# Folding attention vectors into head weights: weight blocks as the stationary operand

## What was changed

Before, the 128 x 8 block of `a_cols` was the weights and 512 columns of the transposed head weights moved past it, in 16 matmuls; the result lay in 8 rows, was copied out by VectorE and turned by four transposes. After, each 128 x 128 block of the transposed head weights is the weights and the 8 columns of `a_cols` move past it, in 64 matmuls that add up in 32 columns of one bank, which is the layout the transposes produced. Copy, transposes and their two semaphores are gone; the rounding into `u_split` behind is unchanged.

```diff
-                    last = mm(u_rows_ps[0:2 * NH, :], a_cols[:, h, ot, :], wt_raw[:, h, ot, :],
-                              start=h == 0 and ot == 0, stop=h == NH - 1 and ot == OT - 1)
+                    for ft in range(FT):
+                        last = mm(u_ps[:, ft * 2 * NH:(ft + 1) * 2 * NH], wt_raw[:, h, ot, ft * P:(ft + 1) * P],
+                                  a_cols[:, h, ot, :], start=h == 0 and ot == 0 and ft == 0,
+                                  stop=h == NH - 1 and ot == OT - 1, skip_group_check=True)
             last.then_inc(folded, 1)
             pe.wait_ge(const_done, 1)
-            pe.wait_ge(u_rows_done, 1)
-            for ft in range(FT):
-                last = transpose(u_ps[:, ft * 2 * NH:(ft + 1) * 2 * NH], u_rows[0:2 * NH, ft * P:(ft + 1) * P],
-                                 ident[0:2 * NH, 0:2 * NH])
-            last.then_inc(u_ps_done, 1)
             pe.wait_ge(u_done, 1)
             logits_rows(0)
             logits_of(0)
...
             dve.wait_ge(folded, 1)
-            nc.vector.tensor_copy(u_rows[0:2 * NH, :], u_rows_ps[0:2 * NH, :]).then_inc(u_rows_done, 1)
-            dve.wait_ge(u_ps_done, 1)
             u_view = u_ps[:, 0:FT * 2 * NH].rearrange("p (f k) -> p f k", f=FT)
```

More of the change, by code:

```diff
@@ L113, in build @@
                 nc.sbuf_tensor("a_cols", [P, NH, OT, 2 * NH], F32) as a_cols, \
-                nc.sbuf_tensor("u_rows", [P, F], F32) as u_rows, \
+                nc.sbuf_tensor("unused_rows", [P, F], F32), \
                 nc.sbuf_tensor("x_t_first", [P, FT, CP, P], F32R) as x_t_first:
@@ L166, in build @@
         g_banks = h_ps + x_ps
-        u_rows_ps, u_ps = t_ps[0]
+        u_ps = t_ps[0][1]
         ot_ps, hid_ps, y_ps = x_ps[0], h_ps, t_ps[CHUNKS % 2]
@@ L181, in build @@
         u_hi_done = sem("u_hi_done")
-        folded, u_rows_done, u_ps_done, u_done = sem("folded"), sem("u_rows_done"), sem("u_ps_done"), sem("u_done")
+        folded, u_done = sem("folded"), sem("u_done")
         wo_hi_done, wo_lo_done = sem("wo_hi_done"), sem("wo_lo_done")
```

## The program it belongs to

```python
def _gat_heads(x, adj, W, a):
    O = W.shape[-1]
    Wh = jnp.einsum('bnf,hfo->bhno', x, W)
    f1 = jnp.einsum('bhno,ho->bhn', Wh, a[:, :O])
    f2 = jnp.einsum('bhno,ho->bhn', Wh, a[:, O:])
    e = f1[:, :, :, None] + f2[:, :, None, :]
    e = jnp.where(e > 0, e, LEAKY_ALPHA * e)
    e = jnp.where(adj[None, None] > 0, e, NEG_INF)
    attn = jax.nn.softmax(e, axis=-1)
    return jnp.einsum('bhnm,bhmo->bhno', attn, Wh)
...
h = jax.nn.elu(_gat_heads(x, adj, W_heads, a_heads))
out = jax.nn.elu(_gat_heads(h, adj, W_out[None], a_out[None])[:, 0])
ffn = jnp.maximum(out @ w1 + b1, 0.0) @ w2 + b2
x = _layernorm(x + _layernorm(ffn + out) * gamma + beta)
```

## The kernel as it stood

| | before |
|---|---|
| time, median of 3 runs | 2145.02 us (2144.32 to 2145.63) |
| span of the profiled execution | 2143.3 us, 42396 instructions |
| PE (matmul) busy | 2107.0 us, 98% |
| PEld (weight load) busy | 1898.5 us, 89% |
| DVE busy | 1603.3 us, 75% |
| ACT busy | 997.6 us, 47% |
| POOL busy | 966.8 us, 45% |
| chain of work that ended last | PE 93%, POOL 2%, DVE 1%, issue 1% |

### One profiled run, no edit

The page is one execution under the profiler, slowest core; times in us unless marked ns, Lnnn a source line. Parts: engine busy times, 40 slices in busy tenths (PEclk is TensorE's granted clock), DMA queues, the critical chain, the costliest instruction groups (busy, mean ns, idle before and its releaser), DMA issues.

```text
span 2143.3 us, 42396 instructions
## 1 busy us (share of the span) xinstructions
PE 2107.0 (98%) x13670; PEld 1898.5 (89%) x13670; DVE 1603.3 (75%) x3311; ACT 997.6 (47%) x2287; POOL 966.8 (45%) x1017
## 2 busy tenths in 40 slices
PE   6999999999999999999999999999999999999997
PEld 3899999999999999999999999999999989999996
DVE  4877777777777777777777777777777679999998
ACT  4544444444444444444444444444444444444343
POOL 3533333333333333333333333333333247777776
PEclk8999999999999999999999999999999999999999
DMA  8111111111111111111111111111111223333332
GB/s 291 30 40 41 40 39 39 39 39 39 39 39 41 42 40 39 39 39 39 39 39 39 39 39 39 42 41 39 39 39 40 73 85 137 119 138 124 127 137 89
DMA packets 73862, 134.05 MB, mean 63 GB/s; under 512 B 8672, under 2 KB 8800, under 8 KB 73824
## 3 DMA queue, kind: packets, MB, share of 16 engines
q1 hardware_dynamic: 73824, 133.57, 18.8%
HBM read 99.98 MB, written 33.55 MB: 62 GB/s over the span
## 4 chain that ended last, share of the span: by engine, by line
PE 93%; POOL 2%; DVE 1%; issue 1%; ACT 0%; DMA 0%; POOLq 0%; DVEq 0%; SPq 0%; ACTq 0%
PE h_ps L477 11%; PE h_ps L478 11%; PE h_ps L476 11%; PE t_ps L493 11%; PE t_ps L492 11%; PE t_ps L494 11%; PE h_ps L580 3%; PE h_ps L582 3%; PE h_ps L581 3%; PE t_ps L596 2%; PE t_ps L594 2%; PE t_ps L595 2%; PE x_ps L460 1%; PE x_ps L459 1%; PE h_ps L460 1%; PE h_ps L459 1%
## 5 line engine op out<-in xcount | busy, mean ns | idle before, releaser
L1255 POOL TENSOR_TENSOR h_lo<-h_full,h_hi 128x256 fp32r<-128x256 f32 x512 | 402.7, 787 | 1002.1 <-ACT h_hi L775 992.6
L476 PE MATMUL h_ps<-g_hi,wh_hi 128*128 128x256 f32 x2048 | 583.6, 285 | 0.6 <-DVE h_full L1062 0.5
L478 PE MATMUL h_ps<-g_hi,wh_lo 128*128 128x256 f32 x2048 | 577.1, 282 | 0.0
L477 PE MATMUL h_ps<-g_lo,wh_hi 128*128 128x256 f32 x2048 | 575.8, 281 | 0.0
L1060 DVE TENSOR_SCALAR h_full<-h_full 128x256 f32<-128x256 f32 x512 | 249.3, 487 | 384.0 <-ACT h_full L740 382.6
L476 PEld LDWEIGHTS h_ps<-g_hi,wh_hi 128*128 128x128 f32 x2048 | 387.3, 189 | 35.3 <-DVE h_full L1062 1.1
L477 PEld LDWEIGHTS h_ps<-g_lo,wh_hi 128*128 128x128 f32 x2048 | 387.0, 189 | 30.7
L493 PE MATMUL t_ps<-wo_lo,h_hi 128*128 128x512 f32 x1024 | 405.5, 396 | 0.0
L492 PE MATMUL t_ps<-wo_hi,h_hi 128*128 128x512 f32 x1024 | 405.2, 396 | 0.0
L494 PE MATMUL t_ps<-wo_hi,h_lo 128*128 128x512 f32 x1024 | 400.7, 391 | 0.0
L478 PEld LDWEIGHTS h_ps<-g_hi,wh_lo 128*128 128x128 f32 x2048 | 386.7, 189 | 0.0
(11 more groups left out here) (162 smaller groups left out, 3895.5 us busy)
## 6 DMA issues: line engine op xcount, KB each, us to landing
x_dup<-in_x SPq DMA_DIRECT2D x248, 128.0 KB, 2.5
attn<-in_x_t SPq DMA_DIRECT2D x64, 256.0 KB, 2.8
mid<-o_buf SPq DMA_DIRECT2D x64, 256.0 KB, 2.0
o_in<-mid SPq DMA_DIRECT2D x32, 512.0 KB, 3.6
x_again<-in_x SPq DMA_DIRECT2D x32, 512.0 KB, 4.3
out<-res SPq DMA_DIRECT2D x64, 256.0 KB, 2.0
wt_raw<-in_w_heads_t SPq DMA_DIRECT2D x4, 1024.0 KB, 9.3
wh_raw<-in_w_heads SPq DMA_DIRECT2D x4, 1024.0 KB, 16.6
```

Of the source, the lines that this page charges most:

```text
L476: mm(to, w_hi, g_hi[:, h, ft, :], start=ft == 0, stop=False)
L477: mm(to, w_hi, g_lo[:, h, ft, :], start=False, stop=False)
L478: last = mm(to, w_lo, g_hi[:, h, ft, :], start=False, stop=ft == FT - 1)
L1255: tt(h_lo[:, v % RING, :], h_full[:, v % RING, :], h_hi[:, v % RING, :].bitcast(F32), ALU.subtract)\
```

## A guess before measuring

TensorE's fold was taken to bound the first 27 us, its shift reaching the kernel's end nearly whole: 10.5 us late, minus 1.2 (tail), plus 0.8 (logits), minus 1 (transfers), so +9 us, 2154 us; range 2142 to 2157.

## On the chip

Run time stayed within half a per cent, up by 0.5%.

The changed kernel takes 2155.26 us (median of 5, 2155.05 to 2156.73) beside 2145.38 us for the kernel before (median of 5, 2144.32 to 2145.94): 9.9 us more, a ratio of 1.005 with a 95% interval of 1.0039 to 1.0061. It is slower.

What follows compares the result with a forecast made beforehand.

Steps and rivals of the forecast that it cites:

- The main step: Fold: eight moving columns keep the clock low, 128 x 0.213 = 27.3 us, over at 35.9, 10.5 us late.
- one term of the sum: Behind the fold: minus about 1 us for transfers that are done by then.
- the likelier of two cases: Fold: the clock stays at the lower 1.2 GHz level instead of rising to 2.4; slower had chance 0.53.
- The rival: Fold: clock rises after 27 records in 5.7 us; fold over at 26.1, kernel 2144.6 us; chance of within 0.45.
- The tail: Behind the fold: removing the copy of the rows, a wait and four small transposes takes 1.2 us off.
- The logits at the low clock: Behind the fold: the eight logit matmuls start at the lower clock too, plus about 0.8 us.
- The transfers: Behind the later fold: transfers are done by then, minus about 1 us.
- the case of no change: Whole kernel: the clock rises as before, time 2144.6 us; chance of within 0.45.
- The bound on a faster fold: Before the logits: ScalarE's rounding of x, fed by a transfer, limits any gain to 3 us; faster had chance 0.02.

## Looking back

### Why the prediction was right

It said 2154 us, slower, and the kernel takes 2155.26, against 2145.38 before. The main step, that the fold would run at the low clock, was right and is shown; one term of the sum failed. Point by point:

- **Main cause: the fold runs at TensorE's low clock from end to end.** The prediction made this the likelier of two cases, and it is what happened: 128 loads in steps of 0.213 us, the fold over at 36.17 us instead of 25.40, so 10.8 us late where 10.5 was forecast (the rest is a start 0.13 us later and a last record 0.15 us longer than its step). That the clock and not the load itself is the cause is shown by one edit: with 128 moving columns instead of 8, and the same 64 matmuls and loads, the fold took 16.48 us instead of 27.45 and the kernel 2145.07 us beside 2144.65 for the kernel before. With the clock raised by four 512-column matmuls ahead of the fold and eight columns kept, the first 32 of its 128 records took 3.71 us, then the granted clock fell to 0.50 during unbroken loading, and the rest ran at 0.213 us a record (kernel 2153.78 us). With the same start and 128 columns the granted clock stayed at 1.00 through the fold, which took 14.8 us of matmul time.
- The Trainium skill, "TensorE: Matmul & The Clock Gate", section "LDWEIGHTS (loading the stationary operand)", gives a load's time as its columns divided by 1.2, in ns, so 107 ns for 128. The steps of 0.116 us at the high level agree within a tenth; at the low level the same load took 0.213 us, twice that.
- **The rival, that the clock would rise as before and the time not change, was wrong for eight columns.** Its sum was near for what it described: it put the fold's end at 26.1 us and the time at no change, and with 128 moving columns, which do let the clock rise, the fold ended at 25.00 and the kernel took 2145.07 us beside 2144.65.
- **The tail.** Taking away the copy and the four transposes was to give 1.2 us. The gap from the fold's end to the rounding of its result shrank from 1.28 to 0.03 us.
- **The logits at the low clock** were to add 0.8 us; the stretch from the rounding to the copied logits grew by 1.13, and 0.30 more was lost up to the first attention, where the matmuls that spread the first scores now ran at the low clock too. This term was too small by 0.6 us.
- **The transfers** were to give back 1 us, since they would be over by the time work needed them. That step failed: POOL's first work on the head weights is 10.95 us late, the first head tile's low part 10.74, the last one 11.0. So 0.2 us came back at first and nothing in the end. The output weights are asked for only once the fold is over, and their request moved from 25.43 to 36.19 us with it. Whether a transfer holds anything up there was not tested by itself.
- **That the number is so close owes something to luck.** The errors of the terms add up: 0.3 us from the fold, 0.6 from the logits and 1.0 from the transfers make 10.95 us of delay in the traces where the sum had 9.1. The medians differ by 9.9 us, with an interval of 8.4 to 13.1 us (0.39% to 0.61% of 2145.38) that holds both. The profiled execution of the changed kernel was the slowest of its five. And the range, 2142 to 2157 us, had room for the case of no change too; what the runs confirm is the choice between the two clocks, not the last microsecond.
- **The bound on a faster fold left out what in fact took the gain.** The prediction allowed up to 3 us, limited by ScalarE's rounding of x. The kernel before, with four 512-column matmuls put in TensorE's wait ahead of the fold, had its fold over 2.1 us earlier and took 2145.36 us beside 2144.65. ScalarE's rounding was indeed the next thing to be waited for (its copy of the logits followed the rounding of x at once, some 0.2 us after TensorE was done), yet VectorE had the logits 1.96 us earlier. What ate these was POOL: VectorE's two roundings of the logits then ran beside POOL's subtractions of x and lasted 1.14 and 1.18 us instead of 0.17 each. With a faster fold and those subtractions held back, both were at 0.17 us again.

### What to carry to other kernels

Before turning the operands of a matmul around to save a transpose, count not only the loads but what the turned form leaves for the array to do: 64 matmuls with 8 moving columns took 27.45 us where 16 with 512 columns had taken 16.81, and the same 64 with the columns repeated to 128 took 16.48. Padding the moving operand with repeats cost nothing here, since the load set the pace: at the high clock 32 records took 3.71 us with 8 columns and 3.81 with 128. And ask of any gain at a kernel's start which other engine's work it will now run beside: 2 us won on TensorE went into two VectorE operations of eight elements a partition.

### What the runs showed of the hardware that was not expected

- **The high level was lost although TensorE never stopped.** With the clock raised ahead of the fold and 8 columns to each load of 128, the granted clock fell from 1.00 to 0.50 at 13.4 us in the middle of unbroken work (PE busy 1.20 of 1.20 us around the fall and 2.00 of 2.00 behind it, PEld too), and stayed there to the fold's end at 32.85. A wait of 0.20 us shortly ahead of it was not the reason: with 128 columns one of 0.16 us stood at the same place and the clock stayed at 1.00.
- **VectorE waited for POOL by kind of operation, not by size.** While POOL subtracted (four operations in about 5 us, 1.24 us each), a VectorE copy from SBUF to SBUF and operations with two tensors in SBUF lasted up to 1.2 us for 8 elements a partition (0.17 without POOL) and 1.4 for 256 (0.42 without); a reduction (0.42 us) and an addition that reads PSUM and SBUF (0.17 us) beside the same POOL work kept their time. The Trainium skill, "SBUF — State Buffer", section "SBUF: two separate sides", says that VectorE and GpSimd share a pair of ports under an exclusive lock, taken by a VectorE operation with two SBUF inputs or in a fast mode, and that the loser waits out the whole instruction. The traces agree: what was added, up to 1.0 us, is less than one POOL operation of 1.24 us, and the operations with at most one input in SBUF that read PSUM or reduce kept their time. In which mode the copy ran no trace shows.
- **A wait at the wrong place costs twice.** With the first x fetched ahead of the last head's weights, TensorE waited 3.63 us for those weights; the granted clock behind the wait was 0.50, and the 32 records after it took 6.47 us instead of 3.81.
